# Weights of sixteen experts loaded in three places, and the last residual sum moved from GpSimd to VectorE

### Which function is being tuned?

```python
x = x + xattn0(layernorm(x), ctx)        # 32 x 256 tokens of 256, 16 heads
x = x + mixture(layernorm(x))            # 12 experts per token row, top 3
x = x + xattn1(layernorm(x), ctx)        # attention without projections
x = x + moe(layernorm(x))                # 64 experts, top 8, F = 192
# moe, for each expert e:
g = xb[e] @ w_gate[e]; u = xb[e] @ w_up[e]      # xb: up to 128 tokens sent to e
y[e] = (silu(g) * u) @ w_down[e]                # added back to the tokens' rows
```

### What does the change do?

The three first kept experts are loaded where they were. Three more are asked for right behind the ring's first three loads, ahead of the wait for the last scatters. The other ten are asked for in the expert loop, one at each of the experts 2, 6, ..., 38. The residual sum `c_done` of the last sequence, and no other, is issued by VectorE; all users of its semaphore wait as before.

```diff
--- before.py
+++ after.py
@@ -109,7 +109,7 @@
         "d_pos": 789.5, ("av", "A", 0, 0): 20.4, ("av", "A", 1, 0): 32, ("av", "C", 0, 0): 276.2,
         ("av", "C", 1, 0): 347.7, "scatter": (1221.4, 2.64)},
 }
-KEEP = (188.1, 188.2, 188.3) + (189.5,) * 4 + (261.6,) * 9
+KEEP = (188.1, 188.2, 188.3)
 EMPTY = tuple(68 + 3.5 * i for i in range(16))
 W_MIX = (-15, -13, -11, -9, -6, -3, 2, 4.5, 7, 8.5, 10, 12)
 
@@ -294,7 +294,8 @@
         empty_rows = row[0][:, 0, :]
 
         NW, NX, NY, NID = 5, 8, 6, 8
-        KEPT, EVERY = len(KEEP), NE // len(KEEP)
+        KEPT, AT_DISPATCH = 16, 3
+        EVERY = NE // KEPT
         WGU = 2 * DT * FH
         gate_flat = [exps_flat[:, i * WGU:(i + 1) * WGU] for i in range(3)]
         gate_flat += [t[:, :, :, :].rearrange("p i t n -> p (i t n)")[:, 0:WGU] for t in (row_mem, x_mem[:, NY // 2:NXB])]
@@ -341,7 +342,8 @@
         c_er = sems("expert_rows", NX)
 
         p_const = sem("pool_const")
-        p_c, p_v, p_xc = (sem(f"pool_{n}") for n in ("ctx_lo", "v", "xc"))
+        p_c, p_v = (sem(f"pool_{n}") for n in ("ctx_lo", "v"))
+        s_xc = sem("layer_c_sum")
         v_mask_bf = sem("vec_mask_bf")
         p_pow = {k: sem(f"pool_pow{k}") for k in "ARCD"}
 
@@ -441,6 +443,12 @@
             for c in range(FIRST):
                 sp.e.dma_start(stage[c][:, 0:chunks[c][2]], chunks[c][1]).then_inc(c_stage[c], 16)
             slots = slots_dram.rearrange("(e c) f -> c e f", c=CAP)
+            def load_kept(i):
+                sp.wait_ge(t_mix, 2 * L * NB - L * (i < KEPT // 2))
+                sp.wait_ge(c_copy, 32 * KEPT)
+                sp.e.dma_start(kept_gu[i], gu_dram[i]).then_inc(c_kept[i // (KEPT // 4)], 16)
+                sp.e.dma_start(kept_down[i], down_dram[i]).then_inc(c_kept[i // (KEPT // 4)], 16)
+
             for what, *a in order:
                 if what == "load_x":
                     b, = a
@@ -465,11 +473,7 @@
                         sp.e.dma_start(gu_dram[i], wgu_in[EVERY * i]).then_inc(c_copy, 16)
                         sp.e.dma_start(down_dram[i], wd_in[EVERY * i]).then_inc(c_copy, 16)
                 elif what == "keep":
-                    i, = a
-                    sp.wait_ge(t_mix, 2 * L * NB - L * (i < KEPT // 2))
-                    sp.wait_ge(c_copy, 32 * KEPT)
-                    sp.e.dma_start(kept_gu[i], gu_dram[i]).then_inc(c_kept[i // (KEPT // 4)], 16)
-                    sp.e.dma_start(kept_down[i], down_dram[i]).then_inc(c_kept[i // (KEPT // 4)], 16)
+                    load_kept(a[0])
                 elif what == "ctx_split":
                     b, = a
                     sp.wait_ge(a_c, b + 1)
@@ -529,8 +533,10 @@
 
                         for n in range(3):
                             load_expert(n)
+                        for i in range(len(KEEP), len(KEEP) + AT_DISPATCH):
+                            load_kept(i)
                         sp.wait_ge(v_co, HALVES)
-                        sp.wait_ge(p_xc, NB)
+                        sp.wait_ge(s_xc, NB)
                         sp.wait_ge(a_out, HALVES)
                         sp.wait_ge(t_out, HALVES)
                         for s_ in c_scat:
@@ -542,6 +548,10 @@
                                     sp.wait_ge(s_, 16 * (NB // 2))
                                 load_expert(3)
                                 load_expert(4)
+                    i = len(KEEP) + AT_DISPATCH + (e - 2) // 4
+                    if e % 4 == 2 and i < KEPT:
+                        sp.wait_ge(t_et, e - 1)
+                        load_kept(i)
                 elif what == "e_gate":
                     e, = a
                     n = ring_no(e) + NW
@@ -625,12 +635,12 @@
                     pool.wait_ge(v_zero, 1)
                     pool.e.tensor_copy(v_x[1][:, :, :, 0:HD],
                                        ctx_tok[:, :, :].rearrange("p t (h r) -> p t h r", h=H)).then_inc(p_v, 1)
-                elif what == "c_done":
+                elif what == "c_done" and a[0] < NB - 1:
                     b, = a
                     pool.wait_ge(v_co, 2 * job_J["C", b] + 2)
                     pool.wait_ge(v_norm["C"], 2 * b + 2)
                     pool.e.tensor_tensor(X[b % NXB][:, :, :], X[b % NXB][:, :, :], ctx_o[:, :, :],
-                                         ALU.add).then_inc(p_xc, 1)
+                                         ALU.add).then_inc(s_xc, 1)
                 elif what == "s1":
                     begun = 4 * a[4] + a[5] + 1
                 elif what == "scatter":
@@ -872,7 +882,7 @@
                     elif kind == "C":
                         dve.wait_ge(v_mix, 4 * L * (b + 1))
                     else:
-                        dve.wait_ge(p_xc, b + 1)
+                        dve.wait_ge(s_xc, b + 1)
                     st = stats[kind]
                     for t in range(TILES):
                         dve.e.bn_stats(st[:, t, :], src[:, t, :]).then_inc(*seq.up())
@@ -908,6 +918,12 @@
                     b, = a
                     dve.wait_ge(a_k, 2 * (b + 1))
                     lo_biased(k_nat, 1, v_k)
+                elif what == "c_done" and a[0] == NB - 1:
+                    b, = a
+                    dve.wait_ge(v_co, 2 * job_J["C", b] + 2)
+                    dve.wait_ge(s_xc, b)
+                    dve.e.tensor_tensor(X[b % NXB][:, :, :], X[b % NXB][:, :, :], ctx_o[:, :, :],
+                                        ALU.add).then_inc(s_xc, 1)
                 elif what == "q_proj":
                     b, = a
                     dve.wait_ge(a_q, q_parts_of(job_J["A", b]))
@@ -956,7 +972,7 @@
                     dve.e.reciprocal(rsum[:, :, :], o[:, :, :, HD]).then_inc(*seq.up())
                     na, ncc = before_J_of[J]
                     dve.wait_ge(t_ot, na)
-                    dve.wait_ge(p_xc, ncc)
+                    dve.wait_ge(s_xc, ncc)
                     dve.wait_ge(v_seq, seq.n)
                     dve.e.tensor_tensor(
                         ctx_o[:, :, h * P:(h + 1) * P].rearrange("p t (h r) -> p t h r", r=HD), o[:, :, :, 0:HD],
```

### What does the profiler show before the change?

One profiled execution on the slowest core, in us unless ns is written; L12 is line 12 of the kernel. 1 busy time (PEld: TensorE's weight loads), 2 busy tenths in 40 slices (PEclk: granted clock), 3 DMA queues, 4 the chain that ended last, 5 costly groups with the idle time before them and its releaser, 6 DMA issues.

```text
span 2813.6 us, 59984 instructions
## 1 busy us (share of the span) xinstructions
PE 2635.2 (94%) x22949; PEld 2193.3 (78%) x22949; DVE 2228.5 (79%) x6134; ACT 1074.5 (38%) x1622; POOL 808.2 (29%) x830
## 2 busy tenths in 40 slices
PE   2799999999999999999999999999999999984999
PEld 2588888888888888888888888888888888863776
DVE  4468888888888888888888888888888888762554
ACT  3224444444444443344444444444433444322332
POOL 1000122222322222223222222222222222226445
PEclk7699999999999999999999999999999999986999
DMA  6266444444344444344344444434443443245997
GB/s 195 67 181 163 106 127 122 132 127 113 105 123 108 101 116 115 92 106 111 97 104 115 111 110 105 114 103 102 107 107 87 101 100 73 60 89 150 229 236 168
DMA packets 322210, 336.02 MB, mean 119 GB/s; under 512 B 46676, under 2 KB 302751, under 8 KB 321412
## 3 DMA queue, kind: packets, MB, share of 16 engines
q1 hardware_dynamic: 286404, 307.37, 42.4%
q0 software_dynamic: 33792, 18.52, 3.9%
q10 hardware_dynamic: 1728, 6.29, 0.7%
HBM read 191.65 MB, written 221.81 MB: 147 GB/s over the span
## 4 chain that ended last, share of the span: by engine, by line
PE 77%; DVE 16%; issue 2%; DMA 1%; ACT 1%; POOL 1%; SPq 0%; ACTq 0%; POOLq 0%; DVEq 0%
PE mixp L1341 34%; PE attn_out L1277 6%; DVE nm L938 6%; PE first L1243 5%; PE second L1261 5%; DVE hid L1030 4%; PE misc L1214 3%; PE mixp L1443 3%; PE misc L1172 3%; PE misc L1377 2%; PE second L1462 2%; PE misc L1416 2%; PE misc L1226 2%; PE misc L1288 2%; PE first L1398 2%
## 5 line engine op out<-in xcount | busy, mean ns | idle before, releaser
L644 POOL DMA_INDIRECT expert_slots<-row_mem,sidx x512 | 506.5, 989 | 1065.6 <-PE first L1243 771.0
L759 ACT ACTIVATE exps<-second 128x1024 f32<-128x1024 f32 x512 | 525.7, 1027 | 728.2 <-PE second L1261 718.2
L1341 PE MATMUL mixp<-w_h,r_part_h 128*128 128x256 f32 x3072 | 666.9, 298 | 11.1 <-DVE hid L1030 6.4
L938 DVE TENSOR_REDUCE nm<-first 128x4 f32<-128x1024 f32 x508 | 619.3, 1219 | 26.7 <-PE first L1243 23.3
L1341 PE MATMUL mixp<-w_h,r_part_l 128*128 128x256 f32 x3072 | 610.4, 280 | 0.0
L1341 PE MATMUL mixp<-w_l,r_part_h 128*128 128x256 f32 x3072 | 610.0, 280 | 0.0
L1341 PEld LDWEIGHTS mixp<-w_h,r_part_h 128*128 128x128 f32 x3072 | 468.0, 189 | 61.3 <-DVE hid L1030 22.8
L1341 PEld LDWEIGHTS mixp<-w_l,r_part_h 128*128 128x128 f32 x3072 | 469.4, 188 | 0.0
L1341 PEld LDWEIGHTS mixp<-w_h,r_part_l 128*128 128x128 f32 x3072 | 469.0, 188 | 0.0
L1030 DVE SCALAR_TENSOR_TENSOR x_mem<-mixp,C,x_mem 128x256 f32<-128x256 f32 x768 | 335.0, 478 | 69.8 <-PE mixp L1341 66.2
L1030 DVE SCALAR_TENSOR_TENSOR hid<-mixp,C,hid 128x256 f32<-128x256 f32 x704 | 301.8, 477 | 105.9 <-PE mixp L1341 105.8
(11 more groups left out here) (235 smaller groups left out, 3584.1 us busy)
## 6 DMA issues: line engine op xcount, KB each, us to landing
kst<-k_parts SPq DMA_DIRECT2D x256, 192.0 KB, 4.0
qst<-q_parts SPq DMA_DIRECT2D x256, 192.0 KB, 4.6
q_parts<-nat_h SPq DMA_DIRECT2D x128, 256.0 KB
k_parts<-ctx_part_h SPq DMA_DIRECT2D x64, 256.0 KB, 2.5
k_parts<-nat_h SPq DMA_DIRECT2D x64, 256.0 KB, 5.7
q_parts<-nat_l SPq DMA_DIRECT2D x64, 256.0 KB
exps<-in_wgu SPq DMA_DIRECT2D x30, 384.0 KB, 4.1
expert_slots<-row_mem SPq DMA_DIRECT2D x16, 642.0 KB, 6.4
```

Source lines behind the costliest of these rows:

```text
L644: pool.e.indirect_dma_start(out=slots_dram, out_offset=bass.IndirectOffsetOnAxis(ap=sidx[b % 2][:, t, k:k + 1], axis=0), in_=row[b % 2][:, ...
L759: act.e.activation(exps[:, j % NU, :, :, :].rearrange("p k t s -> p (k t s)"), second[:, :, :].rearrange("p k s -> p (k s)"), ACT.Exp, sca ...
L938: dve.e.tensor_reduce(nm[u % 2][:, :, 2 * j:2 * j + 2].rearrange("p t k -> p k t"), (mixp_mem if in_mixp(b, kind, j) else first)[:, :, :]. ...
L1341: m = pe.e.matmul(mixp[q % 2][:, t * D:(t + 1) * D], src[i][:, dt, t * P:(t + 1) * P], wmix[n][j][:, l, dt, :], start=(k == 0), stop=(k == ...
```

### What were the times without the change?

| what | value |
|---|---|
| median of three runs | 2814.53 us (2812.98 to 2815.26) |
| profiled execution: its own time, its span | 2815.3 us, 2813.6 us |
| busy: TensorE, VectorE, GpSimd | 94%, 79%, 29% of the span |
| first expert's rows asked for, fourth expert's transpose begins | 2599.51 us, 2609.91 us |
| gate matmuls of two experts that follow each other begin | 2650.82 us, 2653.96 us |
| kept weights asked for | 3 at 2516.6 to 2519.4 us, 4 at 2532.3 to 2536.2 us, 9 at 2540.3 to 2549.0 us |
| ring's first three loads asked for | 2581.77 to 2584.6 us |

### What was predicted before the run?

The prediction took GpSimd to set the pace up to the first expert and an always busy TensorE in the expert loop. It summed 2814.5 - 1.2 (residual sum moved) + 1.5 (waiting for weights) = 2814.8 us, range 2811 to 2826.

### Did it help?

The edit hardly moved the run time (+0.23%).

| | before | after |
|---|---|---|
| median of 33 runs | 2813.81 us (2811.53 to 2816.52) | 2820.12 us (2814.02 to 2826.32) |
| ratio | | 1.0023, 95% interval 1.0017 to 1.0028 |
| profiled execution: its own time, its span | 2815.3 us, 2813.6 us | 2821.47 us, 2819.7 us |
| last of the scatters issued | 2597.34 us | 2595.88 us |
| fourth expert's transpose begins | 2609.91 us | 2607.49 us |

The change costs 6.3 us, and its runs spread over 12.3 us where those of before spread over 5.0 us. In the traces the fourth expert begins 2.4 us earlier, and from there to the last result it takes 3.8 us more. The last add is issued 7.7 us behind that result and not 2.9 us. Together: -2.4 + 3.8 + 4.9 = 6.3 us; the spans differ by 6.1 us.

The account below looks back on a forecast made before the run.

Parts of the forecast that it names:

- moving the residual sum to VectorE shortens the row of scatters by 1.2 us: Last attention half to first expert: sum out of GpSimd's queue, last sixteen scatters and first expert about 1.2 us earlier.
- nothing for the loads that left the last attention: Last attention: the scatters' issue did not wait for the kept loads, so their leaving counts for nothing.
- The three beside the last scatters: Three kept loads at about 2585 us, beside an idle TensorE, should have landed before the last scatter.
- 1.5 us of TensorE waiting for weights: Expert loop: ten added loads bring demand near the best slice; the five-deep ring hides most lateness, 1.5 us remains.
- The prediction's strongest case for slower: Expert loop: mean rate is the ceiling, adds hold GpSimd up, about 2824 us; slower by over 0.2% given 0.35.
- ten times 1.9 us, less 9 us that prefetch hides: Expert loop under the ceiling: four experts take 14.4 us, 1.9 us too long, ten times; some 9 us hidden.
- a ceiling of 243 GB/s: DMA engines in the expert loop: mean rate over its share, 231 / 0.95, taken as the most they move.
- the 279 GB/s that the forecast had as demand: Expert loop: four experts with one kept load move 3.5 MB in 12.55 us, close to the best slice, 287 GB/s.
- The likeliest outcome, within 0.2% of before: Whole kernel: within 0.2% given 0.57, against 0.08 for faster and 0.35 for slower by over 0.2%.

### Why was the prediction right in its range and wrong in its sum?

**The main cause of the outcome.** The kernel is 6.3 us slower because ten kept experts' weights, 5.9 MB, now share the DMA engines with the experts' adds to the output. GpSimd may have only two adds in flight, so each waits for the one two before, and with the loads each lands later. Before, an add landed 5.4 us after its issue, and the chain of waits shows about 0.8 us more from a landing to the next add on GpSimd: 6.2 us for two adds, where TensorE gives two results every 6.27 us. There was next to no reserve. With the loads an add lands after 6.6 us, that is 7.4 us for two, and from 2620 to 2740 us GpSimd issued 34 adds and not 38. Three runs show this. With the ten loads alone put back into the last attention the kernel took 2812.5 us, and with the ten in the loop but cut to 40 KB of 576 KB each 2812.6 us (before, same chip: 2814.2 us). With all ten loads whole and up to four adds in flight, half of them sent elsewhere to make them independent, it took 2814.5 us. On the same chip before took 2815.1 us, and the changed loads with the rule of two, and with the sum still on GpSimd, 2822.4 us.

**Where the lateness went.** A part came back to TensorE in the loop, over VectorE, which had to wait until an add had freed its index column: the loop took 3.8 us longer, and 2.7 us of it stand as idle time of TensorE from 2620 to 2740 us. These waits also kept the adds from falling further behind: an add went out at most 13.8 us behind the copy of its result (before: 2.9 us). At 2740 us, with the kept loads in, 41 results had been copied and 37 adds issued; before it was 41 and 40. Then the adds landed after 5.0 us (median of 2740 to 2800 us), so the row was a little faster than TensorE, about 0.2 us an add as estimated from 5.0 and 0.8 us for two against 6.27 us. The lag shrank from 10.6 us at 2740 us to 6.3 us four adds before the end, and there was no time for the rest. The last results come faster than the others, and the last add went out 7.7 us behind its copy and not 2.9 us.

**Right: moving the residual sum to VectorE shortens the row of scatters by 1.2 us.** From the first to the last of the final 48 scatters GpSimd took 62.4 us before and 61.2 us after; with the sum alone moved 60.9 us, with the loads alone moved 62.5 us. The times by themselves do not resolve it. The sum alone gave 2813.03 us, ratio 0.9995. That kernel, the one with the ten loads back in the last attention and the one with the ten cut small took 1.1 to 1.7 us less than before on the same chip, each with an interval that holds 1.

**Right: nothing for the loads that left the last attention.** The scatters' issue did not move with them: with the sum on VectorE the same 48 scatters took 60.9 us while ten or all thirteen of those loads were in their old places, and 61.2 us with all thirteen gone. The three beside the last scatters were free as well. They landed 7.1 to 9.2 us after their issue, ahead of the last scatter, as forecast; with them there and the ten back in the last attention the kernel took 2812.49 us.

**Wrong: 1.5 us of TensorE waiting for weights.** The prediction took this for the whole price of the ten loads in the loop. It is the term that failed, in what it waits for and in size. The kept loads delayed the ring's weights, from 4.2 to 6.1 us, and the five buffers hid all of it: no wait for weights shows in the loop. I added up a cost for the deepest prefetch and none for the shallowest one, the two adds in flight. Most of what it takes was on record: 5.4 us of landing and an expert every 3.14 us in the rows, two in flight in the kernel. In place of the 1.5 us the loop lost 3.8 us and the tail 4.9 us.

**Half right: the way in which it would be slower.** The prediction's strongest case for slower, about 2824 us, named adds that hold GpSimd up. But it took its price (ten times 1.9 us, less 9 us that prefetch hides) from a ceiling of 243 GB/s. There is no ceiling there: the change moved 266 GB/s. Plain writes or four adds in flight reached 278 GB/s, the 279 GB/s that the forecast had as demand, with TensorE busy all the time. A mean rate divided by a mean busy share is not what the engines can do.

**The range held in part by luck.** The time, 2820.1 us, fell between the sum, 2814.8 us, and this case, and the range reached so high because of a ceiling that does not exist. The likeliest outcome, within 0.2% of before, did not come: the ratio is 1.0023, slower by over 0.2%, though its interval (1.0017 to 1.0028) holds 1.002.

The Trainium skill says, on the page "DMA: Bandwidth & Descriptors", section "Issuing engines are not separate DMA queues", that transfers started by the scalar, sync or gpsimd engine run on the same 16 DMA engines and interleave. The traces agree: loads issued by the sync engine moved the landing of GpSimd's adds from 5.4 to 6.6 us.

### What carries over to other kernels?

Before filling a hole in the DMA traffic, list every stream that shares the engines with its depth in flight, its landing time and its period: what broke first here was the stream where landing plus reissue was nearest to depth times period, however few bytes it moves. A gap in the rate is not spare time if such a stream has no reserve. And a row of transfers that falls behind recovers only by what it is faster than its producer: here 4 us in the last 65 us of the loop, at about 0.2 us an add. Whether loads placed earlier in the loop would leave it time enough was not tried.

### What did the runs show of the hardware?

- The DMA share does not tell how full the engines are. Before it was 0.96 at 233 GB/s in the loop; with ten more experts' weights and four adds in flight it was 1.02 at 278 GB/s, and with plain writes in place of the adds 0.90 at the same 278 GB/s.
- An indirect add of 128 rows of 1 KB to DRAM landed after 5.4 us in the loop of before and after 6.6 us beside the kept loads. The same transfer as a plain write landed after 4.6 us beside the kept loads and after 3.0 us from 2740 to 2800 us, when they were over and adds, in the changed kernel, landed after 5.0 us. GpSimd spent 1.55 us on the issue of an add and 0.97 us on that of a write.
- The Trainium skill, page "DMA: Bandwidth & Descriptors", section "Anatomy of one DMA — SWDGE (gpsimd) path", gives a fit of about 2.0 us plus the bytes over 436 GB/s for a DMA from GpSimd. By it 128 KB would be an estimate of 2.3 us. No run here shows so little for an add; the least was 3.4 us in the trace of the change, and the measurements decide. Of the plain writes the quickest landed after 2.3 us.
- With four in flight the adds to one region landed after 7.2 us in the median and those to the other after 5.1 us, alternating in pairs. The runs do not say why.
